# A recommendation model on one core: another split of the products of pairs, and a new order of the stages

## The chip, the cores and the metric

The kernel runs on one core of a Trainium2 chip. The metric is the device time in microseconds (us) of one execution, the median of several. Engines: TensorE (PE in the profile, its weight loads PEld), VectorE (DVE), ScalarE (ACT), GpSimd (POOL), SyncE (SP), and 16 DMA engines that serve the queues of SyncE, ScalarE and GpSimd.

## The reference

For each of 512 samples there are 13 dense features and 26 sparse indices. With `mlp(x)` a chain of `relu(x @ W + b)`:

```
dense_out = mlp(dense, 13 -> 512 -> 256 -> 128)
embeds    = emb_tables[f, sparse[:, f]]               # 26 tables of 12500 x 128
features  = concat(dense_out, embeds)                 # 512 x 27 x 128
inter     = einsum('bnd,bmd->bnm', features, features)
concat    = concat(dense_out, inter[upper triangle])  # 128 + 351
out       = mlp(concat, 479 -> 1024 -> 1024 -> 512 -> 256 -> 1)
```

All is float32. Large products are taken as three float32r products of split operands (high x high, high x low part of the weight, low part of the data x high).

## The kernel before

The samples are four tiles (k = 0 to 3) of 128, each two half tiles (s = 0 to 7) of 64. `stages()` writes out one order by hand, a list of stages, and each engine runs through that list and does its part of each stage; semaphores join them. So the order of the list is the order on every engine.

Stages, by the name in the list: `C p` casts piece p of the top weights to its high part on ScalarE. `W p` (pieces 0 to 11) copies the high part through TensorE into PSUM and VectorE subtracts it from the raw weights; `R p` (12 to 16) subtracts from SBUF (L691). `B0`, `B1`, `G2`, `B2`, `BD` are the bottom layers; `DS` splits their output D. `F s,j` is a feature job: TensorE transposes up to four gathered blocks into one of four banks `psT` (L441), and ScalarE (j = 3: VectorE) copies them to `FT` (L613). Each half tile has 13 gathers, so jobs of 4, 4, 4 and 1. `D0 s` puts the dense output into FT.

`G s` are the products of pairs (`gram`, L464): for each of the 64 samples one call multiplies its features with themselves, 26 by 26, into one of two banks `psG`; four samples stand in four column groups of 32. Half tile 1 is split: `GL` (low pairs, after the first two feature jobs) and `GH` (high pairs). `EL s` takes the low pairs from PSUM to a tile `low` on 14 partitions (L627), two groups of samples on VectorE and two on ScalarE. From there DMAs move them to their rows of X (`move_rows`, `move_last`; L358, L363): five per half tile on SyncE, or three on SyncE and two on ScalarE where the order holds `LM s` (s = 3, 5, 7). `EX s` copies the high pairs straight into X (L642), and `X s` casts X's half to `Xhi` and makes `Xlo` (L726, L728).

`M k,layer,n,t0,t1` are the products of the top layers (L493): for block t of the input three matmuls of 512 columns, here called a triple. Layer 0's block 0 is the dense part; for tiles 1 to 3 it is computed early (`ZD`) and added later. Blocks 1 to 3 are X and wait for both halves' `X`. `Z` adds the bias and leaves PSUM (L742, L745, L748), `A` transposes it back (a turn, L515) and ScalarE applies relu and rounds (L820), `L` makes the low part (L754). `M3` and `Y` are the last layers. Layer 1 has two output halves of eight triples each, so has layer 2 one half of eight per tile for tiles 0 to 2. `wide` holds the biases of the upper layers and the last layer's weights; one DMA on SyncE's queue brings it behind half tile 1's moves (L392).

GpSimd does nothing but the 104 indirect gathers after a short start (L412); gather n goes to block n mod `RING` of `emb` and waits until the feature job that read gather n - RING is done. Its first gather waits for the row numbers that VectorE computes in three steps (L648, L651, L655). The weight pieces come on SyncE's queue, 12 at once and five after the bottom layers.

Of the kernel before, what the change touches and what calls it, by code (L numbers as in the profile page):

```python
# [29 lines left out]

FEATURES = 1 + NUM_SPARSE
SLOTS = 32

HIGH = 15
SETS_T = 3
LOW_ROWS = [14, 11, 8, 5]
LOW_J = [12, 9, 6, 3]
LAST_SLOT, LAST_ROWS = 16, 2
NLOW = HIGH - 1
LOW_MOVES = 5  # L40

SP_MOVES = 3

# [3 lines left out]
GCHUNK = GROUPS // 2  # L47
GBUFS = 2

# [5 lines left out]
SPLIT = (1,)  # L55
RING = 19
# [10 lines left out]
PIECE_LAYER = [0] * 4 + [1] * 8 + [3] + [2] * 4  # L67
# [8 lines left out]
def stages():  # L76
# [7 lines left out]
    def gram(kind, s):  # L84
        return [(kind, s, c) for c in range(2)]

    def zd(k, n):
# [3 lines left out]
             *cast(1, 2), *w(1), ("G2", 0), ("B1", 1, 0, 2), *w(2), *cast(3), ("B1", 1, 2, 4), *w(3),  # L91
             *cast(4), ("G2", 1), ("F", 0, 0), *w(4), ("B2", 0, 1), *cast(5), ("F", 0, 1), *w(5), ("B2", 1, 2), *cast(6), ("BD",),
             ("D0", 0), *w(6), ("F", 0, 2), ("DS",), *cast(7), *w(7), ("F", 0, 3), *cast(8), *w(8), *gram("G", 0),
             *cast(9, 10), ("EL", 0), ("F", 1, 0), ("EX", 0, 0), ("EX", 0, 1), *w(9), ("D0", 1), ("F", 1, 1),
             *w(10), *cast(11), *gram("GL", 1), ("EL", 1), *w(11), *zd(1, 0), ("F", 1, 2), *zd(2, 0), ("F", 1, 3),
             ("X", 0), *zd(1, 1), *gram("GH", 1), *cast(12), ("EX", 1, 0), ("EX", 1, 1), *zd(3, 0),
             ("M", 0, 0, 0, 0, 1), ("M", 0, 0, 1, 0, 1), ("X", 1), *zd(2, 1), *zd(3, 1), *cast(13)]
    for k in range(TILES):
# [26 lines left out]

        more = k + 1 < TILES
        order += m(0, 0, 1, 4) + (f(0, 1) if k == 1 else []) + z(0, 0) + before(("A", k - 1, 2, 0), ("L", k - 1, 2, 0)) + m(0, 1, 1, 3)
        order += turn(0, 0) + m(0, 1, 3, 4) + lo(0, 0) + z(0, 1) + before(("M3", k - 1))
        if k == 0:
            order += f(0, 0) + f(0, 1) + w(12) + m(1, 0, 0, 2) + turn(0, 1) + cast(14) + lo(0, 1) + f(0, 2) + d(0) + w(13)  # L130
            order += m(1, 0, 2, 4) + cast(15) + f(0, 3) + w(14) + m(1, 1, 0, 1) + cast(16) + g("G", 0) + e("EL", 0)
            order += m(1, 1, 1, 4) + e("EX", 0, 0) + e("EX", 0, 1) + d(1) + w(15) + f(1, 0) + m(1, 0, 4, 7) + w(16)
            order += m(1, 0, 7, 8) + f(1, 1) + z(1, 0) + m(1, 1, 4, 6) + turn(1, 0) + lo(1, 0) + m(1, 1, 6, 8) + z(1, 1)
            order += f(1, 2) + m(2, 0, 0, 1) + turn(1, 1) + f(1, 3) + m(2, 0, 1, 2) + lo(1, 1) + g("G", 1) + e("X", 0)
            order += m(2, 0, 2, 8) + e("EL", 1) + e("LM", 1) + e("EX", 1, 0) + e("EX", 1, 1) + z(2, 0) + [("F", 4, 0)]
            order += e("X", 1)
        elif more:
            order += f(0, 2) + f(0, 3) + m(1, 0, 0, 2) + turn(0, 1) + lo(0, 1) + [("Y", k - 1)] + m(1, 0, 2, 4)
            order += g("G", 0) + e("EL", 0) + m(1, 1, 0, 4) + e("EX", 0, 0) + e("EX", 0, 1) + d(1) + f(1, 0) + f(1, 1)
            order += m(1, 0, 4, 8) + z(1, 0) + m(1, 1, 4, 6) + turn(1, 0) + e("X", 0) + lo(1, 0) + f(1, 2)  # L140
            order += m(1, 1, 6, 7) + f(1, 3) + m(1, 1, 7, 8) + z(1, 1) + g("G", 1) + m(2, 0, 0, 1) + e("EL", 1) + turn(1, 1)
            order += lo(1, 1) + e("LM", 1) + m(2, 0, 1, 4) + e("EX", 1, 0) + e("EX", 1, 1) + m(2, 0, 4, 8)
            order += ([("F", 2 * k + 4, 0), ("F", 2 * k + 4, 1)] if k + 2 < TILES else []) + e("X", 1) + z(2, 0)
        else:
            order += m(1, 0, 0, 2) + turn(0, 1) + lo(0, 1) + [("Y", k - 1)] + m(1, 0, 2, 4) + m(1, 1, 0, 1)
# [9 lines left out]
SHARED = [s[1] for s in ORDER if s[0] == "LM"]  # L155
# [9 lines left out]
G_CHUNK = {s: n for n, s in enumerate(s for s in ORDER if s[0] in ("G", "GL", "GH"))}  # L165
G_JOB = {s[:2]: n for n, s in enumerate(s for s in G_CHUNK if s[2] == 0)}
# [31 lines left out]
def low_gram(s):  # L198

    kind = "GL" if s in SPLIT else "G"  # L200
    return G_JOB[kind, s], 1 + G_CHUNK[kind, s, 1]

def high_gram(s):

    kind = "GH" if s in SPLIT else "G"
    return G_JOB[kind, s], 1 + G_CHUNK[kind, s, 1]

def dlrm(nc, tables, sparse, dense, cols, bw0, bw1, bw2, tw0, tw1, tw2, tw3, wide_row, out):  # L210
    with ExitStack() as ctx:
# [6 lines left out]
        ident = sb("ident", [P, P], F32)  # L218
        ident_r = sb("ident_r", [P, P], F32R)
        vec = sb("vec", [P, NCOLS], F32)  # L220
# [4 lines left out]
        FT = sb("FT", [P, SUB, FEATURES], F32)  # L225
# [5 lines left out]
        low = sb("low", [NLOW, NLOW, SUB], F32)  # L231
        z = sb("z", [P, 2, BANK], F32)
        hhi = [sb(f"hhi{n}", [P, (8, 8, 4)[n], P], F32R) for n in range(3)]
        hlo = [sb(f"hlo{n}", [P, (8, 8, 4)[n], P], F32R) for n in range(3)]
# [6 lines left out]
        with ExitStack() as early:  # L241
# [6 lines left out]
            xT = sb("xT", [3 * NUM_DENSE, BANK], F32R, early)  # L248
# [638 lines left out]
```

## Time and profile before

| | |
|---|---|
| median of 3 runs | 179.35 us (179.18 to 179.45) |
| the profiled execution: its time, its span | 180.88 us, 178.8 us |
| TensorE busy, mean granted clock | 160.0 us (89%), 0.962 |
| GpSimd busy | 101.3 us (57%) |
| VectorE, ScalarE busy | 91.3 us, 74.9 us |
| chain that ended last | TensorE 73%, GpSimd 10%, issue 8%, DMA 5% |

The profile is one execution. Busy is the time in which an engine works on an instruction; matmuls are pipelined, so a busy TensorE need not be at its peak. The span cut in 40 equal slices shows for each engine the tenths that it was busy, and for TensorE the clock that the chip granted it. "issue" is time in which an engine waited for nothing that the profile shows. A float32 call of the products of pairs stands in the trace as two matmuls.

### The profile page before, as it was taken

The numbers are of one execution on the slowest core, as the hardware profiler recorded it, in microseconds if no ns is written. First come the engines' busy times: TensorE is split into PE (matmuls) and PEld (weight loads), VectorE is DVE, ScalarE is ACT, GpSimd is POOL, SyncE is SP. The second block draws the span as 40 slices with busy tenths as digits, with TensorE's granted clock in tenths as the row PEclk, the third lists the DMA queues.
The fourth block names the chain that finished last, engine by engine and source line by source line (L and its number), as shares of the span: only waits on it lengthen the run. The fifth ranks groups of instructions, "written<-read, shape, count | busy, mean of one in ns | idle before, by whom it ended". The sixth has DMA issues, their size and how long they took to land.

```text
span 178.8 us, 4614 instructions
## 1 busy us (share of the span) xinstructions
PE 160.0 (89%) x1846; PEld 124.3 (70%) x1846; DVE 91.3 (51%) x233; ACT 74.9 (42%) x170; POOL 101.3 (57%) x112
## 2 busy tenths in 40 slices
PE   0899958399699899975999999999999999999994
PEld 0445625167578687764797787889778887888983
DVE  3324786955445779465153634735363564432322
ACT  2666585756423764425032632632263361111100
POOL 4777777777777777777777777777772000000000
PEclk9999999859879999999699999999999999999999
DMA  3999999933821222223222322322231000000000
GB/s 81 318 379 390 389 329 294 339 86 62 291 59 47 44 58 54 55 56 60 50 56 50 64 55 54 63 50 57 50 66 34 4 7 4 0 0 0 4 0 0
DMA packets 9554, 18.14 MB, mean 101 GB/s; under 512 B 3863, under 2 KB 5143, under 8 KB 9406
## 3 DMA queue, kind: packets, MB, share of 16 engines
q1 hardware_dynamic: 5840, 10.98, 17.5%
q0 software_dynamic: 3328, 6.82, 17.0%
q8 instruction: 15, 0.25, 0.6%
q10 hardware_dynamic: 366, 0.05, 0.2%
q14 instruction: 5, 0.04, 0.1%
HBM read 17.60 MB, written 0.00 MB: 98 GB/s over the span
## 4 chain that ended last, share of the span: by engine, by line
PE 73%; POOL 10%; issue 8%; DMA 5%; DVE 3%; DVEq 0%
PE psO L493 47%; POOL emb L412 10%; PE psG L464 7%; PE psT L441 5%; PE psT L515 5%; DMA emb<-in_tables,rows 4%; PE psT L504 3%; PE psT L565 3%; PE psT L555 1%; DVE X L642 1%; DMA sp_idx<-in_sparse 1%; DVE z L748 0%; PE psT L582 0%; DVE low L627 0%; DVE psT L766 0%
## 5 line engine op out<-in xcount | busy, mean ns | idle before, releaser
L412 POOL DMA_INDIRECT emb<-in_tables,rows x104 | 100.1, 963 | 33.0 <-issue 30.2
L493 PE MATMUL psO<-whi,hhi 128*128 128x512 f32 (+1 forms) x104 | 41.7, 401 | 0.0
L493 PE MATMUL psO<-whi,hlo 128*128 128x512 f32 (+1 forms) x104 | 39.0, 375 | 0.0
L493 PE MATMUL psO<-wlo,hhi 128*128 128x512 f32 (+1 forms) x104 | 38.9, 374 | 0.0
L820 ACT ACTIVATE hhi<-psT 128x512 fp32r<-128x512 f32 (+1 forms) x21 | 12.1, 578 | 46.2 <-PE psT L515 46.2
L754 DVE SCALAR_TENSOR_TENSOR hlo<-psT,hhi 128x512 fp32r<-128x512 f32 (+1 forms) x21 | 14.0, 666 | 23.8 <-ACT hhi L820 23.7
L493 PEld LDWEIGHTS psO<-whi,hlo 128*128 128x128 f32 x104 | 19.6, 188 | 3.7
L493 PEld LDWEIGHTS psO<-whi,hhi 128*128 128x128 f32 x104 | 19.6, 189 | 3.3 <-issue 0.3
L493 PEld LDWEIGHTS psO<-wlo,hhi 128*128 128x128 f32 x104 | 19.7, 189 | 2.5
L613 ACT COPY FT<-psT 128x512 f32<-128x512 f32 x24 | 14.6, 626 | 16.0 <-PE psT L441 15.9
L684 DVE TENSOR_TENSOR wlo<-raw,psT 128x512 fp32r<-128x512 f32 x24 | 15.3, 683 | 10.8 <-PE psT L555 10.7
L642 ACT COPY X<-psG 16x32 f32<-16x32 f32 (+4 forms) x80 | 15.6, 219 | 8.9 <-issue 4.9
L464 PE MATMUL psG<-FT 128*26 128x26 f32 (+2 forms) x1152 | 15.2, 190 | 4.6 <-issue 3.4
L464 PEld LDWEIGHTS psG<-FT 128*26 128x26 f32 (+1 forms) x1152 | 12.6, 103 | 9.5 <-issue 7.4
L441 PE MATMUL psT<-ident,emb 128*128 128x128 f32 x104 | 16.6, 279 | 2.7 <-DMA emb<-in_tables,rows 2.7
L791 ACT CAST whi<-raw 128x1024 fp32r<-128x1024 f32 x17 | 17.3, 1045 | 1.4 <-DMA raw<-in_tw 1.4
L642 DVE COPY X<-psG 16x32 f32<-16x32 f32 (+4 forms) x80 | 15.7, 215 | 3.7 <-PE psG L464 2.6
L441 PEld LDWEIGHTS psT<-ident,emb 128*128 128x128 f32 x104 | 12.8, 143 | 6.2 <-issue 2.5
L627 ACT COPY low<-psG 14x224 f32<-14x224 f32 x16 | 8.8, 550 | 18.6 <-PE psG L464 18.5
L748 DVE TENSOR_TENSOR z<-psO,wide 128x512 f32<-128x512 f32 (+1 forms) x13 | 8.5, 651 | 15.1 <-PE psO L493 13.7
L627 DVE COPY low<-psG 14x224 f32<-14x224 f32 x16 | 8.8, 548 | 10.4 <-PE psG L464 10.2
L555 PE MATMUL psT<-whi,ident_r 128*128 128x512 f32 x24 | 11.9, 572 | 2.1 <-ACT whi L791 2.0
(78 smaller groups left out, 178.1 us busy)
## 6 DMA issues: line engine op xcount, KB each, us to landing
raw<-in_tw SPq DMA_DIRECT2D x17, 512.0 KB, 9.9
emb<-in_tables,rows POOLq DMA_INDIRECT x104, 3.0
wide<-in_wide_row SPq DMA_DIRECT2D x1, 1024.0 KB, 4.7
b<-in_bw SPq DMA_DIRECT2D x1, 512.0 KB, 3.5
b<-in_bw SPq DMA_DIRECT2D x1, 128.0 KB, 3.5
X<-low SPq DMA_DIRECT2D x8, 10.5 KB
X<-low SPq DMA_DIRECT2D x8, 8.2 KB
X<-low SPq DMA_DIRECT2D x8, 6.0 KB
```

The lines of the kernel that those rows point to most:

```text
L412: nc.gpsimd.indirect_dma_start(out=emb[:, n % RING, :], out_offset=None, in_=tables, in_offset=bass.IndirectOffsetOnAxis(ap=rows[:, n:n + ...
L441: last = nc.tensor.transpose(ps[:, P * i:P * i + P], emb[:, n % RING, :], ident[:, :])
L464: last = nc.tensor.matmul(psG[m % GBUFS][32 * q:32 * q + rows, NUM_SPARSE * g + js.start:NUM_SPARSE * g + js.stop], features[:, 0:rows], f ...
L493: last = nc.tensor.matmul(ps, a, b, start=(t == first_kt(k, layer) and i == 0), stop=(last_t and i == 2))
L555: nc.tensor.matmul(ps[:, :], ident_r[:, :], whi[layer][:, t, BANK * n:BANK * n + BANK], start=True, stop=True).then_inc(full, 1)
L613: copy(FT[:, :, slot:slot + w], psT[n % TBUFS][:, 0:SUB * w].rearrange("p (f b) -> p b f", f=w)).then_inc(t_put[n % TBUFS], 1)
L627: last = copy(low[:, :, b::4], pairs(m, b)[0:NLOW, 0:NLOW])
L642: last = copy(at, pairs(m, b)[0:r, j + t0:j + t1])
L684: nc.vector.tensor_tensor(wlo[layer][:, t, at], raw[layer][:, t, at], psT[T_JOB[s] % TBUFS][:, :], ALU.subtract).then_inc(w_lo_made, 1)
L754: nc.vector.scalar_tensor_tensor(out=hlo[layer][:, at, :].rearrange("p a b -> p (a b)"), in0=psT[bank][:, 0:P * (at.stop - at.start)], sca ...
L791: nc.scalar.copy(whi[layer][:, t, :], raw[layer][:, t, :]).then_inc(w_hi_made, 1)
L820: nc.scalar.activation(hhi[layer][:, at, :].rearrange("p a b -> p (a b)"), psT[bank][:, 0:P * (at.stop - at.start)], ACT.Relu).then_inc(h_ ...
```

## The change

- **Half tiles 1, 3, 5 and 7 are split** (before only 1). Low pairs (`GL`) are taken by duos: samples r and r + 32 stand side by side in a new tile `FTL` (16 slots each), and one call loads both (32 columns) and streams both (2 x 14); the crossed blocks are not used. High pairs (`GH`) take two neighbouring rows of `FT`, padded to 32 slots (58 columns loaded, 2 x 12 streamed). So each is 32 calls for 64 samples. The jobs `F s,0` and `F s,1` of these half tiles are copied twice by ScalarE, first to FTL, then to FT.
- **Moves.** For an odd half tile each DMA of low rows is halved (one per 32 samples): six on SyncE, two on ScalarE at `LM s,0`, and the last pairs as four on ScalarE at `LM s,1`. Even half tiles: four and two on SyncE. `low` has two places, so that taking waits for the moves of half tile s - 2.
- **High copies**: four per group of samples instead of five (`EX` on VectorE, `EA` on ScalarE, each both its groups); the places of the pairs (0,1), (0,2), (1,2) are new.
- **X in two parts**: cast and subtraction for block 1, then for blocks 2 and 3; the first triple waits for the first part alone.
- **Start**: the row numbers of the first four gathers are computed ahead of the rest; the identity is cast earlier and TensorE waits for that; X and FT's padding are set by two memsets.
- **Ring** of 17 blocks instead of 19. Pieces 12 to 15 are now layer 2's and 16 is layer 3's. The pieces' loads keep their place; the load of `wide` keeps its place in the queue behind half tile 1's moves.
- **The order** is new in tile 0 and in each tile: in it the last full feature job of an odd half tile stands behind all of layer 1, and two of layer 2's triples and a turn behind that, ahead of the high pairs; half tile 4's products stand in two halves.

```diff
-SLOTS = 32
+FIRST_ROWS = 4
+X_PARTS = 2
+SLOTS = 16
+HALF = SUB // 2
+DUO_GROUPS = HALF // 4
+ROW = 32
-SPLIT = (1,)
-RING = 19
+SPLIT = tuple(range(1, SUBS, 2))
+RING = 17
-PIECE_LAYER = [0] * 4 + [1] * 8 + [3] + [2] * 4
+PIECE_LAYER = [0] * 4 + [1] * 8 + [2] * 4 + [3]
...
+             ("F", 0, 2), *cast(7), ("F", 0, 3), *w(6), *cast(8), *gram("G", 0), ("EL", 0), ("D0", 1), *w(7), ("DS",), *cast(9),
+             ("F", 1, 0), *w(8), ("EX", 0), ("EA", 0), ("F", 1, 1), *cast(10), *gram("GL", 1), ("EL", 1), ("LM", 1, 0), *zd(1, 0), *w(9),
+             ("F", 1, 2), ("LM", 1, 1), ("M", 0, 0, 0, 0, 1), ("M", 0, 0, 1, 0, 1), ("F", 1, 3), ("X", 0), *gram("GH", 1), ("EX", 1),
+             ("EA", 1), ("X", 1), *zd(2, 0), *zd(1, 1), *w(10), *cast(11)]
...
+            order += m(1, 1, 4, 5) + f(1, 1) + m(1, 1, 5, 6) + turn(1, 0)
+            order += g("GL", 1) + e("EL", 1) + lo(1, 0) + e("LM", 1, 0) + first(*cast(15)) + m(1, 1, 6, 8) + z(1, 1) + e("X", 0) + first(("R", 15, 0))
+            order += f(1, 2) + m(2, 0, 0, 2) + turn(1, 1) + e("LM", 1, 1) + f(1, 3) + lo(1, 1) + first(("R", 15, 1)) + m(2, 0, 2, 3)
+            order += g("GH", 1) + e("EX", 1) + e("EA", 1) + first(*cast(16)) + m(2, 0, 3, 8) + ahead(0) + e("X", 1) + z(2, 0) + first(*w(16))
...
+                if s in SPLIT:
+                    for q in range(3):
+                        for u in range(2):
+                            move_rows(sp, s, q, SLOTS * u, HALF * u, HALF * (u + 1), low_moved[1])
...
+                if n == 0 or n == FIRST_ROWS:
+                    pool.wait_ge(idx_step, 3 if n == 0 else 6)
...
+                if kind == "GL":
+                    w = 2 * (js.stop - js.start)
+                    for g in range(DUO_GROUPS):
+                        for q in range(4):
+                            both = FTL[:, 4 * g + q, :, :]
+                            last = nc.tensor.matmul(
+                                psG[m % GBUFS][32 * q:32 * q + 2 * SLOTS, w * g:w * (g + 1)],
+                                both.rearrange("p u f -> p (u f)"), both[:, :, 1 + js.start:1 + js.stop],
+                                start=True, stop=True)
+                elif kind == "GH":
+                    w = 2 * (js.stop - js.start)
+                    n = ROW + NUM_SPARSE
+                    for g in range(GROUPS):
+                        for h in range(2):
+                            both = FT[:, 4 * g + 2 * h:4 * g + 2 * h + 2, :]
+                            last = nc.tensor.matmul(
+                                psG[m % GBUFS][64 * h:64 * h + n, w * g:w * (g + 1)],
+                                both.rearrange("p b f -> p (b f)")[:, 0:n], both[:, :, 1 + js.start:1 + js.stop],
+                                start=True, stop=True)
...
-                        pe.wait_ge(*((d_split, 1) if t == 0 else (x_split, 2 * k + 2)))
+                        pe.wait_ge(*((d_split, 1) if t == 0 else (x_split, X_PARTS * (2 * k + 1) + min(t, X_PARTS))))
...
+            if s[1] in SPLIT and s[2] < F_LOW:
+                wait_duos_free(eng, s[1])
+                first = min(w, SLOTS - slot)
+                copy(FTL[:, :, :, slot:slot + first],
+                     src.rearrange("p (f u r) -> p r u f", f=w, u=2)[:, :, :, 0:first]).then_inc(ftl_put, 1)
...
+                    for i, t in enumerate((slice(0, 1), slice(1, SETS_T))):
+                        nc.vector.tensor_copy(Xhi[:, t, half], X[:, t, half]).then_inc(x_hi_made, 1)
+                        dve.wait_ge(x_hi_made, X_PARTS * n + i + 1)
+                        nc.vector.tensor_tensor(Xlo[:, t, half], X[:, t, half], Xhi[:, t, half].bitcast(F32),
+                                                ALU.subtract).then_inc(x_split, 1)
...
+                    for u in range(2):
+                        if s[2] == 0:
+                            move_rows(act, s[1], 3, SLOTS * u, HALF * u, HALF * (u + 1), last_moved)
+                        else:
+                            move_last(act, s[1], SLOTS * u, HALF * u, HALF * (u + 1), last_moved)
```

## Rows read from the trace of the kernel before

**Rows 1.** The page: busy us with share and count, and GpSimd's 40 slices.

```profile
PE 160.0 (89%) x1846; PEld 124.3 (70%) x1846; DVE 91.3 (51%) x233; ACT 74.9 (42%) x170; POOL 101.3 (57%) x112
POOL 4777777777777777777777777777772000000000
```

**Rows 2.** GpSimd's timeline: start us, us, engine, line, operation [idle before].

```profile
57.88 1.39 POOL L412 DMA_INDIRECT emb<-in_tables,rows  x1 [0.30 <-issue]
...
69.00 1.16 POOL L412 DMA_INDIRECT emb<-in_tables,rows  x1 [0.30 <-issue]
...
133.01 0.94 POOL L412 DMA_INDIRECT emb<-in_tables,rows  x1 [0.30 <-issue]
```

**Rows 3.** The tile `emb`: its gathers (ns, then first and last start), their landing.

```profile
L412 POOL DMA_INDIRECT emb<-in_tables,rows x104: 940/944/1467, 3.7 to 134.3; - x104
...
DMA to landing us min/median/max: 2.6/3.0/7.2
```

**Rows 4.** TensorE's timeline, columns as in rows 2.

```profile
34.95 0.86 PE L441 MATMUL psT<-ident,emb 128*128 128x128 f32 x2 [0.64 <-DMA emb<-in_tables,rows]
...
51.86 0.40 PE L493 MATMUL psO<-whi,Xhi 128*128 128x512 f32 x1
...
77.80 0.50 PE L464 MATMUL psG<-FT 128*26 128x26 f32 x36 [1.15 <-issue]
...
85.15 0.63 PE L493 MATMUL psO<-whi,Xhi 128*128 128x512 f32 x1 [2.06 <-issue]
...
118.41 0.48 PE L493 MATMUL psO<-whi,Xhi 128*128 128x512 f32 x1
...
139.06 0.60 PE L441 MATMUL psT<-ident,emb 128*128 128x128 f32 x4
```

**Rows 5.** VectorE's timeline, columns as in rows 2.

```profile
3.13 0.27 DVE L655 SCALAR_TENSOR_TENSOR rows<-wrap,base 128x104 int32<-128x104 f32 x1
...
46.85 2.07 DVE L642 COPY X<-psG 16x32 f32<-16x32 f32 x10 [2.62 <-PE psG L464]
...
57.77 1.28 DVE L691 TENSOR_TENSOR wlo<-raw,whi 128x512 fp32r<-128x512 f32 x2
...
68.05 2.49 DVE L691 TENSOR_TENSOR wlo<-raw,whi 128x512 fp32r<-128x512 f32 x4
...
84.36 0.29 DVE L726 CAST Xhi<-X 128x192 fp32r<-128x192 f32 x1 [0.91 <-ACT X L642]
...
117.47 0.29 DVE L726 CAST Xhi<-X 128x192 fp32r<-128x192 f32 x1 [1.04 <-DMA X<-low]
```

**Rows 6.** Windows, TensorE: stretch and length, busy (instructions), granted clock, DMA share, GB/s.

```profile
85.00:88.00 3.00, 2.85 (x7) 0.55 0.22 49
```

**Rows 7.** The chain that ended last, in order of time: start us, us, what.

```profile
117.78 0.87 PE psT L441 x8
...
143.70 4.79 PE psO L493 x21
...
148.50 2.32 PE psO L493 x9
```

**Rows 8.** Windows of line 464: busy of PE and PEld, granted clock, DMA share, GB/s.

```profile
42.00:47.00 5.00, 1.94 (x128) 1.68 (x128) 1.00 0.62 168
...
140.00:143.00 3.00, 1.29 (x128) 1.19 (x128) 1.00 0.02 5
```

**Rows 9.** Timelines of the ScalarE and SyncE queues; last, the page's group of ScalarE's copies.

```profile
79.56 1.69 ACTq L358 DMA_DIRECT2D X<-low  x1
...
143.80 0.83 ACTq L358 DMA_DIRECT2D X<-low  x1
144.66 0.70 ACTq L363 DMA_DIRECT2D X<-low  x1
...
113.17 2.51 SPq L358 DMA_DIRECT2D X<-low  x3
...
L613 ACT COPY FT<-psT 128x512 f32<-128x512 f32 x24 | 14.6, 626 | 16.0 <-PE psT L441 15.9
```

More of the change, by code:

```diff
@@ L84, in gram @@
     def gram(kind, s):
-        return [(kind, s, c) for c in range(2)]
+        return [(kind, s)]
     def zd(k, n):
@@ L128, in stages @@
         order += turn(0, 0) + m(0, 1, 3, 4) + lo(0, 0) + z(0, 1) + before(("M3", k - 1))
[L129 to L143, printed above, removed]
@@ L200, in low_gram, with low_moves @@
     kind = "GL" if s in SPLIT else "G"
-    return G_JOB[kind, s], 1 + G_CHUNK[kind, s, 1]
+    return kind, 1 + G_JOB[kind, s]
 def high_gram(s):
     kind = "GH" if s in SPLIT else "G"
-    return G_JOB[kind, s], 1 + G_CHUNK[kind, s, 1]
+    return kind, 1 + G_JOB[kind, s]
+def low_moves(s):
+    subs = range(s % 2, s + 1, 2)
+    return 6 * len(subs), sum(6 for n in subs if n in SPLIT)
 def dlrm(nc, tables, sparse, dense, cols, bw0, bw1, bw2, tw0, tw1, tw2, tw3, wide_row, out):
@@ L298, in dlrm @@
         g_taken_act = sem("g_taken_act")
-        low_moved = sem("low_moved")
+        low_moved = [sem(f"low_moved{n}") for n in range(2)]
+        last_moved = sem("last_moved")
         x_hi_made = sem("x_hi_made")
@@ L444, in gram @@
             def gram(stage):
-                kind, s, c = stage
+                kind, s = stage
+                ahead = kind == "GA"
+                kind = "G" if ahead else kind
                 m = G_JOB[kind, s]
-                if c == 0:
-                    jobs = range(F_LOW if kind == "GL" else FJOBS)
-                    for bank, count in sorted(dict(f_put(("F", s, j)) for j in jobs).items()):
+                if kind == "GL":
+                    pe.wait_ge(ftl_put, F_LOW * (SPLIT.index(s) + 1))
+                else:
+                    for bank, count in sorted(dict(f_put(("F", s, j)) for j in range(FJOBS)).items()):
@@ L459, in gram @@
-                rows, js = {"G": (NUM_SPARSE, slice(0, NUM_SPARSE)), "GL": (HIGH, slice(0, NLOW)),
-                            "GH": (NUM_SPARSE, slice(NLOW, NUM_SPARSE))}[kind]
-                for g in range(GCHUNK * c, GCHUNK * (c + 1)):
-                    for q in range(4):
-                        features = FT[:, 4 * g + q, :]
-                        last = nc.tensor.matmul(
-                            psG[m % GBUFS][32 * q:32 * q + rows, NUM_SPARSE * g + js.start:NUM_SPARSE * g + js.stop],
-                            features[:, 0:rows], features[:, 1 + js.start:1 + js.stop], start=True, stop=True)
@@ new lines, in gram @@
+                if kind == "GL":
+                    w = 2 * (js.stop - js.start)
+                    for g in range(DUO_GROUPS):
+                        for q in range(4):
+                            both = FTL[:, 4 * g + q, :, :]
[13 more added lines that the diff above has]
+                                start=True, stop=True)
+                else:
+                    w = js.stop - js.start
+                    split = GROUPS // 2 if ("GA", s) in ORDER else 0
+                    for g in range(split) if ahead else range(split, GROUPS):
+                        for q in range(4):
+                            features = FT[:, 4 * g + q, :]
+                            last = nc.tensor.matmul(
+                                psG[m % GBUFS][32 * q:32 * q + NUM_SPARSE, w * g:w * (g + 1)],
+                                features[:, 0:NUM_SPARSE], features[:, 1 + js.start:1 + js.stop], start=True, stop=True)
@@ L469, in product @@
+                if not ahead:
+                    last.then_inc(g_full, 1)
             def product(s):
@@ new lines, in put_features, with pairs, wait_moved @@
+            copy(FT[:, :, slot:slot + w], src.rearrange("p (f b) -> p b f", f=w)).then_inc(t_put[n % TBUFS], 1)
+        def pairs(kind, s, b, j0, j1):
+            m = G_JOB[kind, s]
+            js = PART[kind]
+            width = js.stop - js.start
+            n = 1 if kind == "G" else 2
+            bank = psG[m % GBUFS][32 * b:32 * b + 32, 0:GROUPS * n * width]
+            return bank.rearrange("p (g u j) -> p u j g", u=n, j=width)[:, b % n, j0 - js.start:j1 - js.start]
+        def wait_moved(eng, s):
+            by_sp, by_act = low_moves(s)
+            eng.wait_ge(low_moved[s % 2], 16 * by_sp)
+            if s % 2:
+                eng.wait_ge(last_moved, 16 * by_act)
@@ L847, in row_order @@
                 place(t, 32 * q + 32 - LOW_ROWS[q] + i, i, LOW_J[q] + t)
-    for t in range(2):
-        for i in range(1 + t):
-            place(t, LAST_SLOT + i, i, 1 + t)
+    for t, (i, j) in enumerate(((0, 1), (0, 2), (1, 2))):
+        place(t, LAST_SLOT, i, j)
     assert not pair
```

210 lines of the change are left out of this document (113 added, 97 removed).

## The prediction

> **What bounds the kernel now.** I read the page's shares and slices first [rows 1]: TensorE is busy 160.0 us, GpSimd 101.3. GpSimd stays near 7 to 9 tenths up to slice 31: there are two long chains, not one. Then GpSimd's timeline [rows 2] and the summary of its gathers [rows 3]: 104, from 3.7 to 134.3 us, mostly 0.94 of work and 0.30 of issue, a step of 1.25. None waits for a free buffer of the ring. A gather has landed 3.0 us after its start (median), up to 7.2. Then TensorE's timeline [rows 4]. Half tile 7's last full feature job begins at 139.06; its last gather, number 102 counted from 0, starts at 133.01 and has landed at 136.0. TensorE is 3.1 us behind the gathers there. From tile 2's first X product (118.41) to tile 3's (148.50 [rows 7]) TensorE takes 30.1 us, while 26 gathers take 32.5. It catches up 2.4 us per tile, and a faster TensorE would run into the gathers.
>
> What holds TensorE up until then are two waits for X, the matrix of pairs. Tile 0: the last X copies start at 46.85 [rows 5], and the products behind X's split run from 51.86 [rows 4]. Tile 1: X's cast starts at 84.36 [rows 5], TensorE is idle for 2.06, and from 85.15 [rows 4] nine products take 3.88 us at a granted clock of 0.55 [rows 6], mostly 1.2 GHz, where nine take 2.32 [rows 7]: 1.6 lost beside 2.1 of wait. A stop of 1.15 stands ahead, inside half tile 3's products of pairs [rows 4]; the row names nothing for it.
>
> **Part by part.** Sums are against the profiled execution, 178.8 us of span and 180.88 in all (2.1 outside); the median of the runs is 179.35, 1.5 less.
>
> Start: the index steps are done for four columns first. Each takes up to 0.27 for 104 columns [rows 5]; for four columns no row exists, so the gathers start 0 to 0.5 earlier. I take 0.2, as fixed cost should be most of so short a step. Three more steps and the cast of the identity now stand ahead of the dense input: at most 1.0 later for the bottom layers. That is covered, since half tile 1's transposes wait for gathers until 34.95 [rows 4]. Uncovered it costs 1.0. Ring 17 instead of 19: gather 43 (at 57.88 before [rows 2], 57.7 now) needs half tile 2's first job done, which I get at 54.6 below: 3.1 of slack, nothing lost.
>
> Pairs: half tile 1 had 64 calls of low and 64 of high pairs, each traced twice; it gets 32 and 32. Half tiles 3, 5 and 7 keep 64, now 32 by duos (32 columns of weights, 28 streamed) and 32 high ones (58 and 24). The near rows are 64 calls of 26 by 26 in 1.29 us, and of 26 by 12 in 1.94 [rows 8]. I take 0.65 for 32 calls of either kind, half of 1.29. From below, 24 streamed columns instead of 26 save 0.05; from above, the 58 columns count in full, 0.65 x 58/26 = 1.45, 0.8 more per odd half tile.
>
> ScalarE, per odd half tile: two more copies of 0.63 [rows 9], beside TensorE's products; and six DMA issues instead of two (none for half tile 1). They took 0.83 and 0.70, once 1.69 [rows 9]; I take 0.8 for rows and 0.7 for the last pairs, 4.4 us in two places. SyncE issues six where it had three to five, 4.8 us. A move has landed 1.8 after its issue ends: three issued from 113.17 for 2.51 [rows 9], X's cast at 117.47 [rows 5]. The biases' row load stands behind these and comes 1 to 2 us later; no product of layer 1 is finished before 65, so it costs nothing. Ten high copies in 2.07 [rows 5] become eight, 1.9. X in two parts: TensorE needs only the first at once, ready 0.45 after it starts instead of 0.7; the second comes 0.25 later than the whole did and has a triple of products to hide behind.
>
> Tile 0's X, a chain on ScalarE: half tile 1's transposes end at 35.3; two copies and a weight cast to 37.5, low pairs taken by 38.6, two moves to 40.2, two copies to 41.5, four moves to 44.4, high copies to 46.3. With a gap of 0.1 at five places the cast is at 46.8 and the product at 47.3 instead of 51.86. TensorE has work until 44.8: idle 2.5, for which I charge the 1.6 of half clock from tile 1's case. Then tile 0's work in the new order: 30 triples of 0.69 (21 matmuls in 4.79 [rows 7]) 20.7; 46 transposes of 0.109 (eight in 0.87 [rows 7]), turns among them, 5.0; pairs 1.5 + 1.3; a weight and three dense products put off to here 2.6. Sum 31.1: tile 1 begins at 47.3 + 1.6 + 31.1 = 80.0. Its X is ready 5.2 after the last turn of layer 1 (worked out at tile 3), which is 5.3 ahead of that: in time. Half tile 2's first job is done at 48.9 + 2.1 + 3.1 + 0.4 = 54.5.
>
> Tile 2 begins 30.1 later, 110.1. From there to half tile 7's last full job took 139.06 - 118.41 = 20.65; the new order has two triples, 0.65 of low pairs and one feature job more ahead, 2.5. TensorE would be there at 133.3, but gather 102 lands at 133.01 - 0.2 + 3.0 = 135.8. **Here the gathers take over.** Behind it come the job 0.44, two triples 1.4, a turn 0.44: 138.1. ScalarE now issues four moves to 141.0; its copies (1.9) end at 142.9, the last move's landing (1.8) at 142.8, and X's first part is ready at 143.4. TensorE, with transpose 0.1, six triples 4.2 and high pairs 0.65, is there at 143.1. Tile 3 begins at 143.4 instead of 148.50: **-5.1 us**. The 30.3 behind it are the same products. 178.8 - 5.1 + 2.1 = 175.8. If the 1.5 us between profiled execution and median lie in the waits that go anyway, 175.8 stands; if elsewhere, 174.3. I take **175.2**, nearer the first, since the half clock alone is 1.6.
>
> Two rules of the Trainium skill bear on this. The halved moves write runs of 128 bytes where they wrote 256. "DMA: Bandwidth & Descriptors" (Specifications) names 512 B as the least for line rate, so it speaks against them; no run here shows what it does to 10 KB, and the sum goes by the row's 1.8.
>
> Four gathers between 57.88 and 69.00 took 1.10 to 1.47 instead of 0.94, 1.36 in sum [rows 2], each during one of VectorE's subtractions of weights from SBUF (from 57.77 to 70.54 [rows 5]). "SBUF — State Buffer" (SBUF: two separate sides) says that a VectorE instruction with two SBUF inputs can shut GpSimd out of a shared port pair. The trace agrees in place, with six of ten doing nothing. It gives rival (b).
>
> **Rivals.** (a) TensorE or ScalarE stays the bound. High pairs at their upper bound: 2.4 ahead of half tile 7's job, which the room (135.8 - 133.3 = 2.5) just takes, and 0.5 behind it beyond the X chain; the first X 1.5 later: +2.0, 177.2. For it: ScalarE's long chain. Against: the room.
>
> (b) The ten subtractions now stand apart, and each lengthens a gather by the four's mean, 0.34: 3.4 against 1.4. With the gathers as the bound this counts in full: +2.0, 177.2. Against: the six.
>
> (c) No gather is lengthened: job 102 at 134.4, TensorE there at 133.3, so 175.2 - 1.3 = 173.9.
>
> (d) Slower: ScalarE's issues cost the 1.69 of 79.56, about 0.95 more each. Six before tile 0's X: 5.7, half tile 2's first job at 60.2, gather 43 and all behind it 2.5 late. Four before tile 3's X: 3.8. Sum 2.5 + 3.8 - 5.1 = +1.2: 180.5. It decides from a mean issue of 1.6 (10 x 0.82 - 3.1 = 5.1). For: that row is the same move. Against: the later rows.
>
> (e) The change's waits come back elsewhere, the half clock with them, and the sum is within 0.2%.
>
> **How the numbers follow.** Forecast 0.52, (a) 0.13, (b) 0.09, (c) 0.12, (d) 0.09, (e) 0.05. The range takes in (a), (b) and (c) with 0.2 below and the rest of (a) above, 173.7 to 178.3. About 0.2% (0.36 us) is what a measurement of this kernel can tell: faster 0.86, same 0.05, slower 0.09.
>
> **What would show it.** Right: tile 3's first X product at 143 to 144; half tile 7's transposes waiting for a gather; the last gather's start within 0.5 of 134.1; full clock and no wait as tile 1 begins; half tile 1's pairs at 64 traced matmuls each. Wrong: gathers that wait for TensorE (ring); ScalarE issues above 1.2; high pairs above 1.0; every gather landed when TensorE comes (a). The forecast fails most easily at tile 0's first X, seven terms in line on ScalarE.

## The result, and the profile after

The changed kernel takes 185.01 us (median of 4, 184.55 to 185.66) where the kernel before takes 179.26 (178.83 to 179.45): a ratio of 1.0327, interval 1.029 to 1.036. It is 3.3% slower. I had forecast 175.2, range 173.7 to 178.3. The profiled executions differ by 4.4 us of span, 183.2 against 178.8: that of the kernel before, 180.88 us, was slower than its other runs, so 1.3 of the 5.7 us don't show in these traces.

TensorE is busy for longer, and all that was added lies behind the start. First the windows of the kernel after, from one tile's first X product to the next one's and to the end (stretch and length, busy us with counts, granted clock, DMA share, GB/s):

```profile
49.06:83.84 34.78, 34.09 (x404) 27.57 (x404) 23.44 (x57) 19.08 (x39) 26.76 (x27) 1.00 0.28 60
83.84:121.50 37.66, 35.26 (x406) 28.28 (x405) 17.93 (x51) 14.02 (x34) 28.44 (x30) 0.95 0.27 55
121.50:152.85 31.35, 31.35 (x404) 26.06 (x401) 16.36 (x47) 13.85 (x33) 10.39 (x11) 1.00 0.15 29
152.85:183.20 30.35, 27.54 (x165) 23.71 (x163) 10.07 (x20) 3.77 (x7) 0.00 (x0) 1.00 0.01 1
```

The starts before were 51.86, 85.15, 118.41 and 148.50 [rows 4, 7]. So the start gives 2.8 us back, tile 0 costs 1.5, tile 1 costs 4.4, tile 2 costs 1.3, and the rest is as long as before. Now TensorE's timeline after, where the four high passes, each followed by the next tile's first X product, and tile 1's two waits stand:

```profile
43.05 1.35 PE L519 MATMUL psG<-FT 128*58 128x24 f32 x43 [0.45 <-issue]
44.85 1.50 PE L519 MATMUL psG<-FT 128*58 128x24 f32 x21 [0.45 <-issue]
49.06 0.50 PE L559 MATMUL psO<-whi,Xhi 128*128 128x512 f32 x1 [0.66 <-DVE Xlo L825]
...
77.72 2.15 PE L519 MATMUL psG<-FT 128*58 128x24 f32 x64 [0.25 <-DVE FT L688]
83.84 0.47 PE L559 MATMUL psO<-whi,Xhi 128*128 128x512 f32 x1
...
105.42 0.66 PE L581 MATMUL psT<-ident_r,z 128*128 128x128 f32 x4 [0.81 <-DVE z L845]
...
110.03 0.47 PE L559 MATMUL psO<-whi,hhi 128*128 128x512 f32 x1 [0.67 <-issue]
...
112.82 1.57 PE L519 MATMUL psG<-FT 128*58 128x24 f32 x52
114.57 0.32 PE L519 MATMUL psG<-FT 128*58 128x24 f32 x5 [0.18 <-issue]
115.40 0.67 PE L519 MATMUL psG<-FT 128*58 128x24 f32 x7 [0.50 <-issue]
...
147.48 1.89 PE L519 MATMUL psG<-FT 128*58 128x24 f32 x64
```

The waits for X are gone at tiles 1, 2 and 3, as meant. But a pass of 32 high calls (64 traced) takes 3.2, 2.1, 3.2 and 1.9 us, and behind half tile 5's the clock falls:

```profile
112.80:116.30 3.50, 2.75 (x66) 2.43 (x66) 0.65 (x1) 0.00 (x0) 2.81 (x3) 1.00 0.33 63
116.30:119.90 3.60, 3.60 (x10) 2.83 (x10) 2.76 (x12) 1.90 (x8) 2.69 (x4) 0.53 0.27 54
119.90:123.50 3.60, 3.60 (x19) 2.94 (x19) 0.84 (x2) 0.66 (x1) 2.69 (x4) 1.00 0.21 50
```

In the middle window ten products start; nine steps from one to the next take 3.65 us (from 116.33 to 119.98) where nine of 0.23 take 2.07: some 1.6 us lost. (The 19 of the last window hold four short transposes.) Tile 1 had a half clock of 1.6 before too [rows 6], so its 4.4 come out of something else: all its products of pairs, from each pass's start to the next other matmul, take 6.1 where they took 3.8, so 2.3; the two waits of 0.81 and 0.67; less four transposes that now stand in tile 2 (0.4). That is 3.4, and 1.0 that I can't place.

### The profile page after: what moved, and what is told of

Read it like the earlier page. It is cut to its first block, busy times and chain, and to the rows that moved or that the text cites. A ratio compares the mean times of both kernels' runs of the same rounds, so it can differ in the third digit from the quotient of the medians.

```text
span 183.2 us, 4400 instructions
## 1 busy us (share of the span) xinstructions
PE 164.5 (90%) x1718; PEld 128.2 (70%) x1718; DVE 93.7 (51%) x241; ACT 79.6 (43%) x162; POOL 101.3 (55%) x112
## 4 chain that ended last, share of the span: by engine, by line
PE 81%; DVE 4%; DMA 4%; issue 4%; ACT 2%; POOL 2%; ACTq 1%; DVEq 0%
PE psO L559 45%; PE psT L479 6%; PE psG L602 5%; PE psG L519 5%; PE psT L581 5%; DMA emb<-in_tables,rows 3%; PE psT L570 3%; PE psT L619 3%; PE psG L529 3%; PE psG L508 2%; PE psT L629 2%; DVE X L731 2%; POOL emb L450 2%; DMA sp_idx<-in_sparse 1%; PE psO L610 1%
## 5 line engine op out<-in xcount | busy, mean ns | idle before, releaser
L450 POOL DMA_INDIRECT emb<-in_tables,rows x104 | 100.1, 963 | 32.8 <-issue 30.2
L559 PE MATMUL psO<-whi,hhi 128*128 128x512 f32 (+1 forms) x104 | 43.0, 414 | 0.9 <-issue 0.9
L688 ACT COPY FT<-psT 128x512 f32<-128x512 f32 x24 | 15.8, 661 | 16.8 <-PE psT L479 14.9
L479 PE MATMUL psT<-ident_r,emb 128*128 128x128 f32 x104 | 18.1, 286 | 3.6 <-DMA emb<-in_tables,rows 3.4
L731 ACT COPY X<-psG 17x48 f32<-17x48 f32 (+1 forms) x64 | 15.2, 237 | 13.7 <-PE psG L519 10.6
L776 DVE TENSOR_TENSOR wlo<-raw,psT 128x512 fp32r<-128x512 f32 x24 | 15.3, 682 | 10.6 <-PE psT L619 10.6
L731 DVE COPY X<-psG 17x48 f32<-17x48 f32 (+1 forms) x64 | 15.0, 235 | 9.4 <-PE psG L519 7.2
L479 PEld LDWEIGHTS psT<-ident_r,emb 128*128 128x128 f32 x104 | 13.6, 145 | 8.8 <-issue 3.1
L581 PE MATMUL psT<-ident_r,z 128*128 128x128 f32 x80 | 12.3, 274 | 0.8 <-DVE z L845 0.8
L581 PEld LDWEIGHTS psT<-ident_r,z 128*128 128x128 f32 x80 | 9.7, 140 | 3.9 <-DVE z L845 1.6
L519 PE MATMUL psG<-FT 128*58 128x24 f32 x256 | 9.2, 212 | 2.1 <-issue 1.6
L519 PEld LDWEIGHTS psG<-FT 128*58 128x58 f32 x256 | 8.1, 132 | 4.2 <-issue 3.9
```

The lines of the kernel that those rows point to most:

```text
L450: nc.gpsimd.indirect_dma_start(out=emb[:, n % RING, :], out_offset=None, in_=tables, in_offset=bass.IndirectOffsetOnAxis(ap=rows[:, n:n + ...
L479: last = nc.tensor.transpose(ps[:, P * i:P * i + P], emb[:, n % RING, :], ident[:, :])
L519: last = nc.tensor.matmul(psG[m % GBUFS][64 * h:64 * h + n, w * g:w * (g + 1)], both.rearrange("p b f -> p (b f)")[:, 0:n], both[:, :, 1 + ...
L559: last = nc.tensor.matmul(ps, a, b, start=(t == first_kt(k, layer) and i == 0), stop=(last_t and i == 2))
L581: last = nc.tensor.transpose(ps[:, P * i:P * i + P], src[:, P * i:P * i + P], ident[:, :])
L688: copy(FT[:, :, slot:slot + w], src.rearrange("p (f b) -> p b f", f=w)).then_inc(t_put[n % TBUFS], 1)
```

## The experiments

"Starts" are the first X products of tiles 0 to 3 and the end of the span. Ratios are to the kernel before, timed in the same process; differences in us to the kernel after are between processes. A pass is all the calls of one kind for a half tile; "quiet" is said of a pass with no gather beside it.

**High pairs as single rows.** `for q in range(4): matmul(psG[32q:32q+26], FT[:, 4g+q, 0:26], FT[:, 4g+q, 15:27])`, 64 calls of 26 by 12.

> The changed kernel, but the high pairs of the odd half tiles are 64 calls of 26 by 12 in four column groups instead of 32 calls of 58 by 24 in two; all else as changed. Theory T1 (the high calls by two rows are what costs): they took 3.23, 2.07, 3.18 and 1.83 us from their first matmul to the next other one in half tiles 1, 3, 5, 7; single rows take 0.9 to 1.9 each, so 1 us less per half tile, and the half clock behind half tile 5's calls (1.9 us lost) goes: 178 to 181 us against 185.0. Rival T2 (the new order, ScalarE's longer chain and the doubled copies cost): 184.5 to 186, the time just moves to waits for X. Rival T3 (the stops inside the calls come from the number of instructions TensorE has to be fed, whatever their shape): twice the calls, so 186 or more.

Measured: 192.53, ratio 1.068 (1.061 to 1.075). Half tiles 1, 3 and 5 take 4.1 to 4.5 us for the pass, with stops inside and the clock falling before it ends (granted clock 0.74 to 0.87 over the three passes). Half tile 7's, quiet and at full clock, takes 1.96:

```profile
156.16 1.96 PE L517 MATMUL psG<-FT 128*26 128x12 f32 x128
```

That is no less than the 1.89 of the calls of 58 columns, so the pass is not long because of its 58 columns alone. A third form, with the 24 high columns loaded and the 58 streamed, so that four calls fit side by side, could not be built; no run tells what the number of places side by side is worth with the shape kept.

**High pairs twice.** `for g in [*range(GROUPS), *range(GROUPS)]`.

> The changed kernel with every high call of the odd half tiles made twice (same result): 32 more calls of 58 by 24 in four half tiles. T1: each further pass costs what the plain pass costs without its stops, 1.8 to 2.1 us, on TensorE's path: +7.5 to +9, 192.5 to 194. T2 (the calls are cheap, at most 0.65 a pass, as was forecast): +2.6 or less, about 187. T3 (stops by instruction count): each pass brings its own stops, more than +9.

Measured: 194.54, ratio 1.088 (1.084 to 1.092). A further pass costs 2.4 us on the path in the mean (9.5 for four), not 0.65; half tile 5's holds a stretch of half clock. Half tile 7's two quiet passes take 3.60 together, 1.8 each.

**Only half tile 1 split, in the order of after.** `SPLIT = (1,)`, the full pass where the high one stood.

> The changed kernel with only half tile 1 split, as before; half tiles 3, 5 and 7 get their full 26 by 26 products, low pairs and moves where their high pairs stood, the order otherwise as changed. It shows what the split buys. T1: TensorE's own work falls by about 1.5 to 2.5 us per half tile, but X then comes about 8 us behind the products (1.1 for the low pairs, 4.6 for six issues, 1.8 to land, 0.5), of which 4 are covered: 3 to 4 us of wait at each of three tile starts, and half clock behind them: 185 to 192. T2 (ScalarE's extra copies and issues are the cost, and they go here): 180 or less.

Measured: 193.04, ratio 1.079 (1.070 to 1.088). Waits for X of 3.51, 3.78 and 3.33; behind the first two stands a half clock, behind the third, at 159.04, the granted clock stays at 1.00. In this order the split is needed; what the order is worth is the next run's question.

**The start and tile 0 of after, the order of before behind.** `SPLIT = (1, 3)`; from tile 1 on the old order, with half tiles 5 and 7 in one pass.

> The kernel after, with the start and tile 0 as they are (half tiles 1 and 3 split), but with the order of the kernel before from tile 1 on: half tiles 5 and 7 as one pass of 64 calls in their old place, their moves as before (three issues on SyncE, three on ScalarE). Theory S (the split of half tiles 5 and 7 bought nothing, as X was in time there before, and its passes, the half clock behind the one of half tile 5 and the two VectorE waits cost the time): first X product of tile 1 at 83.8 as in the kernel after, then 33.26 less the half clock's 1.6 that has no cause now = 31.7 for tile 1, 30.1 for tile 2, 30.3 behind: span 176, 177.5 to 178.5 in the timed runs, slightly faster than the kernel before. Rival R (what costs is in the whole: wider rows of the feature matrix, the shorter ring, copies in more parts): tiles 1 and 2 take 1 to 3 us more than before's, span above 178.5. Rival C (the half clock comes from the pass of half tile 5 wherever it stands): tile 1 takes 33.3 again, span 177.5.

Measured: 179.20 (12 runs), ratio 1.000 (0.9975 to 1.0031); starts 48.86, 83.92, 115.60, 145.95, 176.8. Tiles 1 and 2 took 31.7 and 30.35, as theory S said, but the time did not come down to its 177.5 to 178.5. Splitting half tiles 5 and 7 and the new order from tile 1 on, taken together, are the whole loss; start and tile 0 are worth nothing net: this trace is 2.0 shorter than that of before (176.8 against 178.8), but the timed runs are equal.

**High calls of half tiles 3, 5, 7 dropped** (all but the first two of each 32). `for g in range(GROUPS if s == 1 else 1)`.

> The kernel after, with only the first 2 of the 32 calls for the high pairs of half tiles 3, 5 and 7 (their results are left wrong). It measures what these calls cost on the path. Theory S (they cost their own time, and the one of half tile 5 the half clock behind it too): 1.9 + 3.0 + 1.7 + 1.9 = 8.5 less, span about 174.7; the nine products behind half tile 5's go on at full clock (0.23 each). Rival H (the clock falls anyway, as its cause lies ahead of the pass: the waits of 0.81 and 0.67 in tile 1): 6.6 less, 176.6, and products of 0.43 behind it still. Rival N (other chains, VectorE's or the gathers, take over): under 3 us less, and waits for X or for a gather in place of the calls.

Measured: 178.86, ratio 0.998 (0.996 to 1.001), 6.2 less than the kernel after (8.5 expected); starts 49.84, 82.63, 115.36, 146.60, 176.9. No half clock at tile 1's end, whose stretch is 4.9 shorter. Tile 2's is 0.1 shorter only: there TensorE now waits for X (0.99), so its pass was partly cover.

**VectorE's order.** `z(1, 0)` ahead of `e("EX", 0)` in tile 1, `lo(1, 0)` ahead of `e("EL", 1)`.

> The kernel after with two changes of VectorE's order only: in tile 1 the sum with the bias of layer 1's first half stands ahead of half tile 4's high copies, and in tiles 0, 1 and 2 the low part of layer 1's first half stands ahead of the low copies of the odd half tile. Theory: the waits of 0.81 (TensorE for z in tile 1) and 0.67 (for the low part) are VectorE's queue and go: 1.5 less, 183.5. Rival: the copies behind come later by as much and the waits move to X or to the high pass: no change within 0.3. Rival H of the run before: with these waits the half clock goes too: 3.4 less, 181.6.

Measured: 186.57 (183.62 to 188.52), ratio 1.041 (1.036 to 1.046); span of the profiled one 181.8. Both waits are gone and the half clock with them, but 0.92 and 0.79 of wait for feature copies came ahead of other passes. The six runs scatter on both sides of the kernel after's 185.01, so what the order of VectorE is worth in time stays open; the 183.5 expected isn't shown.

**Without gathers from number 17 on (after), from 19 on (before).** `for n in range(RING)` on GpSimd.

> The kernel after without the gathers from number 17 on: the first 17 rows of indices are gathered, and the transposes of later half tiles read the same buffers again without a wait (wrong values, the same work for every engine but GpSimd and the queues). Theory G (the gathers' transfers or descriptors slow the short matmuls of the pairs, and cause their stops): the high passes of half tiles 1, 3 and 5 take 1.8 like the one of half tile 7 (3.23, 2.07, 3.18, 1.83 in the kernel after), the low ones 0.7, none has a stop, tiles 0 and 1 are 2 to 3 us shorter. Rival I (the stops are TensorE's own supply of instructions, 128 short ones in a row, whatever the gathers do): stops of 0.2 to 1.8 stay in passes that follow a fetch, and the passes that had none keep their time within 0.2. The time between starts beside half tile 1's wait for gathers going is then nearly the same.

> The kernel before without the gathers from number 19 on (later transposes read the same buffers again without a wait; values wrong, the work of TensorE, VectorE and ScalarE the same), to set beside the kernel after without them (173.5 of span, 175.67 timed, with high passes of 1.89, low ones of 0.76, full ones of 1.25 to 1.27 and no stop). Theory G (gathers slow each pass and cause the stops, and the change has more and longer passes to slow): full passes 1.27 here too, no stop; tile 1's wait for X (2.06) stays nearly whole, since the copies and moves make it; span 171 to 174, so both kernels are then within 2 us of each other, where with gathers they are 5.7 apart. Rival O (the order of tiles 1 and 2 is the worse one even without gathers): this kernel stays 4 or more below 173.5, under 169.5.

Measured: after 175.67, ratio 0.980 (0.975 to 0.985); before 173.26, ratio 0.973 (0.959 to 0.986). The same passes of the kernel after, now on TensorE's timeline without gathers:

```profile
66.98 0.76 PE L508 MATMUL psG<-FTL 128*32 128x28 f32 x64
72.97 1.89 PE L519 MATMUL psG<-FT 128*58 128x24 f32 x64 [0.26 <-DVE FT L688]
...
105.97 1.89 PE L519 MATMUL psG<-FT 128*58 128x24 f32 x64
...
124.72 1.25 PE L529 MATMUL psG<-FT 128*26 128x26 f32 x128
```

No stop, no half clock behind half tile 5: 1.89 is TensorE's own time for the pass. And the kernel before without gathers:

```profile
40.41 1.13 PE L464 MATMUL psG<-FT 128*26 128x12 f32 x112
43.18 0.29 PE L464 MATMUL psG<-FT 128*26 128x12 f32 x16 [1.64 <-issue]
...
72.82 0.50 PE L464 MATMUL psG<-FT 128*26 128x26 f32 x36 [1.43 <-issue]
80.18 0.47 PE L493 MATMUL psO<-whi,Xhi 128*128 128x512 f32 x1 [2.11 <-issue]
```

Its full passes shrink too (1.28 to 1.29, one of 1.61 in half tile 4), but the two stops stay, after the same 112 and 92 traced matmuls. So there are two kinds of stop. And the clock stays full (1.00) behind both stops and behind the wait for X of 2.11. The kernels are 2.4 us apart without gathers (0.75% by their ratios) and 5.7 with them: gathers are a large part of the loss, not all of it.

**The kernel before again.** Unchanged.

> The kernel before, unchanged, profiled again. The profiled execution that the prediction was made from took 180.88, 1.5 more than the median of the timed runs (span 178.8; timed runs have spans near 176.9). Theory A (the 1.5 to 2 us lie in tile 1, where the half clock cost 1.6 and a stop of 1.15 stood in half tile 3's products of pairs): now span 177 and tile 0's or tile 1's stretch (33.29 and 33.26) is about 1.7 shorter, tile 2 and the tail (30.1, 30.3) are unchanged. Rival B (they lie in the start): the first X product of tile 0 begins at 50.2 instead of 51.86, the stretches unchanged. Under A part of what the change was to win was not in the timed runs at all.

Measured: 180.54 (2 runs) against 177.88 in the same process, ratio 1.014 (0.999 to 1.028); starts 52.14, 85.72, 118.76, 148.65, 179.0. The half clock at 84 to 88 (granted clock 0.70) and both stops (1.44 and 0.92) are there again. But theory A isn't refuted by that, since this execution was long too. The two traces have spans of 178.8 and 179.0 and mean granted clocks of 0.962 and 0.952; the 23 runs timed beside the mixed kernel have 176.1 to 179.0, in the median 177.1 at 0.969. So the usual run has less half clock than the trace that I read, and where is not known. That two sets of runs of the same text beside each other differ by 2.7 us in the median (the interval just reaches no difference) stays open; the 5.7 of the change is twice that, and 4.4 of it show in the traces stretch by stretch.

**What in the gathers does it.** First plain transfers in the ring: `dma_start(emb[:, n % RING], tables[P*n:P*n+P])`.

> The kernel after, where each gather from number 17 on is a plain transfer of 128 adjacent rows of the tables into the same buffer, issued by GpSimd under the same waits (values wrong; the same 64 KB in rows of 512 bytes, no indices). Theory T (traffic into SBUF slows the passes, whoever addresses it): high passes above 2.1 and stops as in the kernel after, wherever transfers fall beside them. Rival D (it is GpSimd's work on the gather's descriptors that slows them): high passes 1.89, full ones 1.27, no stop, as in the run without gathers; span near 173.5.

Measured: 176.28, ratio 0.990 (0.976 to 1.003), high passes 1.86 to 1.89. They ran in bursts, few beside a pass. So three more, in which TensorE reads 13 buffers only and GpSimd works on the other four: gathers, plain transfers (each waits for the last but one), or `memset(emb[:, 13:17])`.

> The kernel after, but TensorE reads the first 13 buffers of the ring all along and waits for 13 gathers only; the other 91 gathers go to four buffers that nobody reads, at GpSimd's own pace. The same gathers as in the kernel after, tied to nothing. If gathers slow the passes by running beside them: high passes 2.1 to 3.2 and stops as in the kernel after, in half tiles 1, 3 and 5; if it was TensorE's waits for gathers (their semaphores) that made them slow: 1.89 each.

> As the run before, but the 91 are plain transfers of 128 adjacent rows (64 KB in rows of 512 bytes), each issued when the last but one has landed, so that one or two are always under way. If traffic slows the passes: high passes above 2.1, full ones above 1.27. If it is GpSimd's making of a gather's descriptors: 1.89 and 1.27 (in the run with transfers tied to the ring, few fell beside a pass).

> As the two before, with no transfer after the 13th gather: GpSimd instead writes zeros into the four unread buffers (128 by 512), 110 times on end. If GpSimd's being at work or its writes to SBUF slow TensorE's short matmuls: high passes above 2.1. If not: 1.89, 1.27, 0.76, as without gathers; VectorE's copies may be longer.

Measured: 182.19, ratio 1.020 (1.013 to 1.027); 174.68, 0.978 (0.971 to 0.985); 175.15, 0.981 (0.974 to 0.987). TensorE's timeline with the free gathers, then with the free plain transfers:

```profile
40.86 1.51 PE L525 MATMUL psG<-FT 128*58 128x24 f32 x46 [0.45 <-DVE FT L694]
42.81 1.34 PE L525 MATMUL psG<-FT 128*58 128x24 f32 x18 [0.44 <-issue]
...
104.27 1.34 PE L514 MATMUL psG<-FTL 128*32 128x28 f32 x64
...
111.14 1.89 PE L525 MATMUL psG<-FT 128*58 128x24 f32 x64
```

```profile
39.95 1.89 PE L522 MATMUL psG<-FT 128*58 128x24 f32 x64 [0.45 <-DVE FT L691]
...
99.91 0.96 PE L511 MATMUL psG<-FTL 128*32 128x28 f32 x64
```

Gathers that nobody waits for slow the passes as before: in half tile 1, 46 matmuls at 33 ns, a stop, 18 at 74; half tile 3's high pass took 2.5. But half tile 5's, which I expected to be slow too, took the quiet 1.89 while gathers started at 111.14 and 112.40, so not every pass beside gathers is slowed, and what decides is open. Plain transfers at the same mean traffic don't slow the high passes (105 GB/s over the span against 101), nor does a busy GpSimd, whose memsets lay beside half tiles 1 and 3 only (they end at 84.4). One low pass, 0.96 for 0.76, is the clearest thing that the plain ones lengthened. So it is neither the traffic nor GpSimd's being at work; what is left is something in a gather by indices, of which making its descriptors is my guess. By which path that reaches TensorE wasn't tried.

**The code shifted.** First the kernel after with 32 small calls (128 instructions) ahead of everything; then the kernel before with 40 ahead, and 24 where it waits for tile 1's X, so that the packets' borders move in tile 0 only.
> The kernel after with 32 more small calls of TensorE (26 by 26, the identity by itself, result unused) before its first transposes, where it waits for its input until 4.84: 128 more instructions ahead of everything, so that the packets of 256 instructions, which TensorE's queue fetches, fall half a packet earlier everywhere. Start up to 0.7 later. Theory F (the stops inside passes come from fetching code at the border of a packet, made late by the gathers): the stops in the passes of half tiles 1 and 5 (at 44.40 and 114.39, after 43 and 52 of 64 traced matmuls) move to other places or vanish, and others come in passes that had none. Rival G (what stops them has to do with the pass and the gathers only): the high pass of half tile 1 stops again after 43 to 48 matmuls, the later ones within 0.3 of the kernel after's time.

> The kernel before with 40 small calls of TensorE (26 by 26, result unused) where it waits for its first input, and 24 where it waits for tile 1's X: 160 and 96 instructions, 256 together, so that the borders of the packets of 256 instructions fall elsewhere in tile 0's products of pairs and where they were from tile 1 on. Rival (the stops come back in other passes, half tile 2's first, with the border 159 into it): 1.2 back, 0.5 to 1% faster. Rival (position isn't it): stops stay in the passes of half tiles 1 and 3, same time.

Measured, after shifted: 186.81, ratio 1.049 (1.036 to 1.062). Its high passes stop after 44, 49 and 49 matmuls in half tiles 1, 3 and 5 (after: 43, none, 52), so the shift did not take these stops away, and a new stop stands in a plain product right behind a full pass of 256 instructions:

```profile
138.60 0.39 PE L559 MATMUL psO<-wlo,hhi 128*128 128x512 f32 x1 [1.15 <-issue]
```

Measured, before padded: 177.98 (6 runs) against 178.59, ratio 0.997 (0.993 to 1.001). Its timeline:

```profile
43.00 2.23 PE L464 MATMUL psG<-FT 128*26 128x12 f32 x128
48.76 0.40 PE L495 MATMUL psO<-whi,Xhi 128*128 128x512 f32 x1
...
71.10 0.33 PE L441 MATMUL psT<-ident,emb 128*128 128x128 f32 x1 [0.44 <-DMA emb<-in_tables,rows]
73.53 1.81 PE L464 MATMUL psG<-FT 128*26 128x26 f32 x128
82.34 0.51 PE L495 MATMUL psO<-whi,Xhi 128*128 128x512 f32 x1 [0.87 <-DVE Xlo L735]
...
137.58 0.30 PE L441 MATMUL psT<-ident,emb 128*128 128x128 f32 x1 [0.36 <-DMA emb<-in_tables,rows]
```

Both stops (1.75 and 1.15) are gone, the half clock too, and tile 0 starts 3.1 earlier. So it is the position that decides whether they stand there. Now TensorE waits for gathers three times (0.44, 0.39 and 0.36), which takes part of it back: the span is 2.4 less than the trace of before, but the timed medians differ by 0.6, which this interval doesn't tell from nothing. The limit that I had forecast for the changed kernel shows in this one.

## Why the prediction was wrong, step by step

- **Start: right, but for the high pass.** First gather at 3.56, half tile 2's first job done at 54.6 (54.5 forecast), no wait for the ring; ScalarE's issues about 0.81 and 0.65 each in the median, so rival (d) didn't occur. Nor did (b): the gathers are busy 100.1 us in both kernels. Tile 0's first X product at 49.06, not 47.3: the high pass of half tile 1, counted as 0.65 and hidden behind ScalarE's moves, took 3.2 and ended at 46.28, 2.1 behind the last move.
- **Tile 0's work: too short.** The half clock of 1.6 that I charged there did not come (granted clock 1.00), and the work took 34.8, not 31.1. The pairs took 4.7 for 2.8, and 30 triples 22.3 for 20.7: I had priced a triple from an unbroken row of 21 products, but the first product behind a transpose takes 0.31 to the next, not 0.23. The term that did not come hid 1.6 of the 3.7.
- **Pairs: the step that failed most.** "I take 0.65 for 32 calls of either kind", with 1.45 as upper end for high ones. Low: 1.2, 1.0, 1.3, 0.76. High: 3.2, 2.1, 3.2, 1.9, each above my bound, and so is the quiet 1.89. I scaled a pass by columns and took the near row from 140 to 143 [rows 8], when the gathers are over. Two rows that I should have read beside it, TensorE's timeline before, with the quiet one last:

```profile
97.53 2.06 PE L464 MATMUL psG<-FT 128*26 128x26 f32 x128
...
128.81 2.06 PE L464 MATMUL psG<-FT 128*26 128x26 f32 x128
...
141.08 1.29 PE L464 MATMUL psG<-FT 128*26 128x26 f32 x128
```

Two factors were missing. The gathers' is shown (1.29 to 2.06 here). The other is the shape's own price: without gathers a traced load and matmul takes 9.9 ns at 26 by 26 and 11.9 at 32 by 28, where four calls stand side by side in groups of 32 output partitions, but 29.5 at 58 by 24, where only two fit. That the number side by side makes the difference is argued, not shown. If loaded and streamed columns counted one by one at the rate of a product, 512 columns in 230 ns, my estimate is 23, 27 and 37 ns for the three: a gain of 2.4, 2.3 and 1.2. The Trainium skill, "TensorE: Matmul & The Clock Gate" (Part 3: Packing small matmuls), measures a speedup of 2.38 for three column tiles side by side with 512 columns streamed; the estimate for four short calls comes near that, in another case. Against such a rule stand the calls of 26 by 12, 17 ns by the same count: four side by side, they took 10.1 in the kernel before without gathers (1.13 for 112) and 15.3 in the quiet pass of the single rows.
- **Tile 1 counted as tile 2.** "Tile 2 begins 30.1 later" took tile 2's stretch for tile 1, whose own row was 33.26: it holds 12 transposes more (1.3) and had the half clock (1.6). The half clock went in the mixed kernel (31.7) but came back here, behind the stops in half tile 5's pass.
- **Nothing asked of VectorE.** z behind ten copies and low parts behind half tile 5's copies: 0.81 and 0.67 of wait. I had priced copies by ScalarE's rows only.
- **The gathers take over: didn't occur.** Half tile 7's last job never waited. The padded kernel's waits show that the limit is there for a TensorE that comes earlier.
- **The wait for X goes: right, and worth less than I summed.** X(5) was ready at 118.15 for a product at 118.41, X(7) at 148.40 for 148.50: in tiles 1 and 2 nothing was to be won, and 1.4 us of TensorE's own work per half tile was paid for it (0.76 + 1.89 against 1.27). That is 2.8 of the 4.3 by which tiles 1 and 2 are longer when both kernels run without gathers.

So of the rivals none had it: (a) named the high pairs, with 0.8 more per half tile where 1.2 to 2.6 more came, and the only rival that was slower, (d), hung on ScalarE.

## What to carry to other kernels

Price a new matmul shape by a row of that shape, as many calls side by side and beside the same neighbours, not by columns from the quietest row. When a split is to bring an input earlier, read stretch by stretch whether it was late; pay its passes only there. Compare the time of the profiled execution with the other runs before its waits are added up. When a pass of short instructions stops for 1 to 2 us with nothing named, shift the code: if the stop moves, it was position.

## What the runs showed of the hardware

- Gathers made from indices can slow TensorE's short matmuls. Full passes took 1.27 to 1.29 without them (once 1.61) and 1.5 to 2.1 beside them; high ones 1.89 without and up to 3.2 beside them, though some beside gathers kept the quiet time (0.76 for the low one at 106.56 with VectorE's order changed, 1.89 for half tile 5's high one beside the free gathers). Products of 512 columns followed each other by 0.23 in both cases.
- Stops of 0.87 to 1.75 at places 190 to 194 above a multiple of 256 instructions of TensorE's program, each behind 180 to 260 short ones, in six kernels (before, before without gathers, single rows, high twice, split only first, after shifted). The fetch of a packet of 16 KB begins 2.3 to 2.8 us before each stop ends. That the instructions come too late fits all of it; it is shown only that position decides.
- The clock and what TensorE did before: it fell to its lower level behind half tile 5's pass with 0.7 of stops, some us after the two waits of 0.81 and 0.67 (after), and behind the same pass in the shifted kernel; it did not fall behind the passes of half tile 5 with 0.3 of stops or none (VectorE's order, free gathers). A single wait doesn't foretell it: behind waits for X of 2.06 and 2.29 it fell (before, twice), behind 2.11 and 3.33 it did not (before without gathers, split only first).
